# Row maxima that run 18 units ahead of the exponentials, with negated maxima prepared per group of four heads

### What is the reference?

```python
scores = jnp.einsum('bhqd,bhkd->bhqk', qh, kh) * scale       # b=4, h=16, q=k=512
mask = jnp.arange(Lkv)[None, :] <= jnp.arange(Lq)[:, None]
scores = jnp.where(mask[None, None], scores, -jnp.inf)
attn = jax.nn.softmax(scores, axis=-1)
out = jnp.einsum('bhqk,bhkd->bhqd', attn, vh)
...
x = x + jnp.tanh(g_xattn[0]) * _L0_xattn_ref(ctx_1024, _layernorm(x, axis=-1), ...)
x = x + jnp.tanh(g_ffn[0]) * _L0_ffn_ref(_layernorm(x, axis=-1), ...)
```

### What was edited?

The max units run 18 units (LEAD) ahead of the exp units through all batches: 18 stand before the first exp unit, then one follows each exp unit, the last 26 of them in the loop of the last batch. Negating, splitting, transposing, evacuating and loading is done per group of four heads, with two buffers, and the three DMAs are issued by ScalarE in place of SyncE. MINUS_AT is [6, 17, 28, 39]: the transposes of the next group follow exp unit 6 of each group, ScalarE evacuates after exponential 7 and issues the DMAs after exponential 8. Some projections shift by a few units.

```diff
-MAX_FROM = 8
+LEAD = 18
-LN_AT, X2T_AT, NODE_AT = 1, 30, 35
-XT_AT, CT_AT, Q_AT, K_AT = 2, 6, 11, 18
+LN_AT, X2T_AT, NODE_AT = 1, 31, 35
+XT_AT, CT_AT, Q_AT, K_AT = 2, 9, 13, 21
+MINUS_AT = [13 - LEAD + 11 * n for n in range(1, 5)]
...
-        MR = sb("MR", [P, 2, TB, H])
-        MP = sb("MP", [P, TB, 3, H], BF16)
-        MT = sb("MT", [3 * H, S], BF16)
+        MR = sb("MR", [P, 2, TB, HG])
+        MP = sb("MP", [P, 2, TB, 3, HG], BF16)
+        MT = sb("MT", [3 * HG, 2, S], BF16)
...
@@ sync
-            def load_minus_max(b):
-                sp.wait_ge(a_free, turn["m", b] + 1)
-                for n in range(3):
-                    sp.dma_start(QK[ROWS + n:ROWS + n + 1, b % 2, 0, :].rearrange("p (h s) -> p h s", h=H),
-                                 MT[H * n:H * (n + 1), :]).then_inc(mt_in[b % 2], 16)
...
-            load_minus_max(0)
             for s in range(SETS):
                 for n in range(FILLS):
...
-                if b + 1 < B:
-                    load_minus_max(b + 1)
                 if b + 2 < B:
                     bounce_in(b + 2)
@@ scalar
+            def load_minus_max(grp):
+                b, hg = divmod(grp, NG)
+                act.wait_ge(a_free, turn["m", grp] + 1)
+                for n in range(3):
+                    act.dma_start(QK[ROWS + n:ROWS + n + 1, b % 2, 0, HG * S * hg:HG * S * (hg + 1)].rearrange(
+                        "p (h s) -> p h s", h=HG), MT[HG * n:HG * (n + 1), grp % 2, :]).then_inc(mt_in[grp % 2], 16)
...
+                        for m, at in enumerate(MINUS_AT):
+                            if NG * b + m + 1 < NG * B:
+                                if NU * hg + u == at + 1:
+                                    evac_minus_max(NG * b + m + 1)
+                                if NU * hg + u == at + 2:
+                                    load_minus_max(NG * b + m + 1)
...
@@ tensor, exp_unit
+                if n % NU == 0:
+                    pe.wait_ge(mt_in[(NG * b + hg) % 2], 48 * ((NG * b + hg) // 2 + 1))
                 if n == 0:
-                    pe.wait_ge(mt_in[b % 2], 48 * (b // 2 + 1))
@@ tensor, main order
-            for n in range(NU * NG):
+            for n in range(LEAD):
                 max_unit(0, n)
-            minus_max(0)
+                if n == NU + 2:
+                    minus_max(0)
...
                     if n < NU * NG:
                         exp_unit(b, n)
-                    if b + 1 < B:
-                        for m in range(maxima_due(n - 1), maxima_due(n)):
-                            max_unit(b + 1, m)
+                        m = NU * NG * b + n + LEAD
+                        if m < NU * NG * B:
+                            max_unit(m // (NU * NG), m % (NU * NG))
+                    for m, at in enumerate(MINUS_AT):
+                        if n == at and NG * b + m + 1 < NG * B:
+                            minus_max(NG * b + m + 1)
...
-                if b + 1 < B:
-                    minus_max(b + 1)
                 by_token(b, NG - 1)
@@ vector
+            def split_max(grp):
+                b, hg = divmod(grp, NG)
+                dve.wait_ge(max_free, NU * (grp + 1))
+                if grp >= 2:
+                    dve.wait_ge(a_full, turn["m", grp - 2] + 1)
+                m = [MP[:, grp % 2, :, n, :] for n in range(3)]
+                link(nc.vector.tensor_scalar(MR[:, 0], MX[:, b % 2, hg], -1.0, None, ALU.mult))
+                link(nc.vector.tensor_copy(m[0], MR[:, 0]))
+                link(nc.vector.tensor_tensor(MR[:, 1], MR[:, 0], m[0], ALU.subtract))
+                link(nc.vector.tensor_copy(m[1], MR[:, 1]))
+                nc.vector.tensor_tensor(m[2], MR[:, 1], m[1], ALU.subtract).then_inc(mp_ready, 1)
+            def maxima(k):
+                if 0 <= k < NU * NG * B:
+                    take_max(k // (NU * NG), k % (NU * NG))
+                    if k % NU == NU - 1:
+                        split_max(k // NU)
...
-            for k in range(NU * NG):
-                take_max(0, k)
-            split_max(0)
+            for k in range(LEAD):
+                maxima(k)
...
-                    if b + 1 < B:
-                        for m in range(maxima_due(k - 1), maxima_due(k)):
-                            take_max(b + 1, m)
+                    if k < NU * NG:
+                        maxima(NU * NG * b + k + LEAD)
...
-                if b + 1 < B:
-                    split_max(b + 1)
                 normalise(b, NG - 1)
```

More of the change, by code:

```diff
@@ L263, in build @@
         for b in range(B):
[L264 to L269, removed]
+            ahead = b + 2 if b + 2 < B else None
+            if ahead:
+                uses += front(ahead, ["xt"])
+            uses += [("a", ("m", NG * b + 1))]
+            if ahead:
+                uses += front(ahead, ["ct", "q"])
+            uses += [("d", ("t", b, 0)), ("a", ("m", NG * b + 2))]
+            if ahead:
+                uses += front(ahead, ["k"])
+            uses += [("d", ("t", b, 1)), ("a", ("m", NG * b + 3))]
             if b:
                 uses += scores(b - 1)
-            uses += [("d", ("t", b, NG - 2))]
+            uses += [("d", ("t", b, 2))]
             if b + 1 < B:
[L274 to L277, removed]
+                uses += [("a", ("m", NG * b + 4))]
+            uses += [("d", ("t", b, 3))]
+            if ahead:
+                uses += front(ahead, ["v"])
             uses += back(b)
@@ L287, in build @@
         scratch = dict(a=ps_a, d=ps_d)
-        def maxima_due(n):
-            return max(0, min(NU * NG, (n + 1 - MAX_FROM) * NU * NG // (NU * NG - MAX_FROM)))
         def claim(pe, what):
@@ L559, in evac_k, with evac_minus_max @@
                 evac_parts(("k", b, 0), 2, 1)
[L561 to L564, removed]
+            def evac_minus_max(grp):
+                if grp >= 2:
+                    act.wait_ge(mt_in[grp % 2], 48 * (grp // 2))
+                evac(("m", grp), MT[:, grp % 2, :], ps_a[0:3 * HG, 0:S // 2].bitcast(BF16))
+            def load_minus_max(grp):
[4 more added lines that the diff above has]
+                        "p (h s) -> p h s", h=HG), MT[HG * n:HG * (n + 1), grp % 2, :]).then_inc(mt_in[grp % 2], 16)
             def evac_pv(b, hg):
@@ L578, in _ @@
             evac_minus_max(0)
+            load_minus_max(0)
             for b in range(B):
@@ L605, in _ @@
                 evac_pv(b, NG - 1)
-                if b + 1 < B:
-                    evac_minus_max(b + 1)
                 if b:
@@ L771, in pv, with minus_max @@
                 last.then_inc(pv_done, 1)
-            def minus_max(b):
-                pe.wait_ge(mp_ready, b + 1)
-                transposes(("m", b), [MP[:, t, :, :].rearrange("p n h -> p (n h)") for t in range(TB)], identb, BF16)
+            def minus_max(grp):
+                pe.wait_ge(mp_ready, grp + 1)
+                transposes(("m", grp), [MP[:, grp % 2, t, :, :].rearrange("p n h -> p (n h)") for t in range(TB)], identb,
+                           BF16)
             def by_token(b, hg):
```

### What did one profiled run look like?

How to read it: one execution, slowest core, us unless ns; L and a number is a source line. 1 busy time by engine, 2 the same in 40 slices (tenths; PEclk the granted TensorE clock), 3 DMA queues, 4 the chain that set the end, 5 groups by cost and what they waited for, 6 DMA issues and landing times.

```text
span 616.6 us, 9613 instructions
## 1 busy us (share of the span) xinstructions
PE 469.9 (76%) x3104; PEld 296.4 (48%) x3104; DVE 300.9 (49%) x791; ACT 209.4 (34%) x430; POOL 152.4 (25%) x173
## 2 busy tenths in 40 slices
PE   2646785999878798789879732029998888879998
PEld 1423322545554355455544522017777667556666
DVE  4254686267556775468742156303444444423443
ACT  1202000455333433335447400005555455322332
POOL 2071700044003510000000000645346643571000
PEclk9997855899998979989999975559999999979999
DMA  8239581996280200900070380246889998541001
GB/s 246 55 125 182 168 173 64 336 326 210 55 154 27 77 1 4 205 1 2 1 205 5 69 140 0 85 148 195 282 270 303 290 277 261 170 118 59 26 27 43
DMA packets 64678, 82.99 MB, mean 135 GB/s; under 512 B 6854, under 2 KB 59827, under 8 KB 64435
## 3 DMA queue, kind: packets, MB, share of 16 engines
q1 hardware_dynamic: 58188, 69.43, 41.2%
q0 software_dynamic: 4608, 12.59, 6.4%
q10 hardware_dynamic: 1834, 0.36, 0.3%
HBM read 55.20 MB, written 39.06 MB: 153 GB/s over the span
## 4 chain that ended last, share of the span: by engine, by line
PE 59%; DVE 18%; issue 7%; DMA 4%; POOL 3%; ACT 3%; ACTq 3%; SPq 2%; DVEq 1%; POOLq 0%
DVE MX L1066 6%; PE ps_max L729 6%; PE ps_pv L767 6%; PE ps_exp L749 5%; PE ps_max L938 4%; PE ps_max L897 4%; PE ps_a L910 3%; PE ps_d L664 3%; PE ps_d L910 3%; PE ps_exp L882 3%; PE ps_a L957 3%; PE ps_a L692 3%; POOL xs_dram L485 2%; PE ps_d L692 2%; PE ps_d L957 2%
## 5 line engine op out<-in xcount | busy, mean ns | idle before, releaser
L1066 DVE TENSOR_REDUCE MX<-ps_max 128x1 f32<-128x384 f32 (+3 forms) x176 | 108.4, 639 | 54.0 <-PE ps_max L733 51.7
L588 ACT ACTIVATE PT<-ps_exp 128x512 f32<-128x512 f32 (+1 forms) x176 | 93.0, 563 | 113.9 <-PE ps_exp L754 111.9
L485 POOL DMA_INDIRECT xs_dram<-XS,POSI x48 | 46.5, 968 | 212.9 <-DVE POSI L1231 169.1
L729 PE MATMUL ps_max<-QK 96*128 96x128 bf16 (+3 forms) x256 | 73.1, 345 | 17.0 <-DVE MX L1066 12.6
L749 PE MATMUL ps_exp<-QK 99*128 99x512 bf16 (+3 forms) x256 | 64.0, 313 | 5.2 <-DMA QK<-MT 4.1
L457 POOL TENSOR_TENSOR Q<-Q,PARTS 128x512 f32<-128x512 f32 x16 | 18.5, 1154 | 153.3 <-ACT PARTS L536 152.5
L882 PE MATMUL ps_exp<-ident,PT 128*128 128x128 f32 x186 | 30.2, 284 | 30.3 <-DMA PT<-xs_dram 30.3
L1250 DVE COPY PT<-QK 128x128 f32 x93 | 18.5, 245 | 71.1 <-PE ps_max L897 58.0
L620 ACT ACTIVATE PT<-ps_exp 128x512 f32<-128x512 f32 (+1 forms) x48 | 28.0, 584 | 62.5 <-PE ps_exp L882 61.6
L733 PE MATMUL ps_max<-maskb,identb 128*128 128x128 bf16 x256 | 48.8, 246 | 0.0
L767 PE MATMUL ps_pv<-PT,VA 128*32 128x128 f32 (+3 forms) x512 | 47.2, 453 | 0.0
(11 more groups left out here) (169 smaller groups left out, 737.6 us busy)
## 6 DMA issues: line engine op xcount, KB each, us to landing
QK<-parts_dram SPq DMA_DIRECT2D x48, 256.0 KB, 7.2
PT<-xs_dram SPq DMA_DIRECT2D x45, 256.0 KB, 4.1
ys_dram<-PARTS SPq DMA_DIRECT2D x45, 256.0 KB, 3.5
parts_dram<-PARTS SPq DMA_DIRECT2D x16, 384.0 KB, 2.5
xs_dram<-in_x_dram SPq DMA_DIRECT2D x3, 1920.0 KB, 25.5
X<-in_x_dram SPq DMA_DIRECT2D x4, 512.0 KB, 9.8
out_dram<-X SPq DMA_DIRECT2D x16, 128.0 KB, 1.7
XS<-in_ctx_dram SPq DMA_DIRECT2D x3, 512.0 KB, 4.9
```

Of the source, the lines that this page charges most:

```text
L485: nc.gpsimd.indirect_dma_start(out=xs_dram[s][:, :], out_offset=bass.IndirectOffsetOnAxis(ap=POSI[:, c:c + 1], axis=0), in_=XS[:, t, :], i ...
L588: nc.scalar.activation(PT[:, grp % 2, heads[0]:heads[-1] + 1, START[j]:START[j] + w], ps_exp[:, k % EXP_BANKS, 0:w * len(heads)].rearrange ...
L729: nc.tensor.matmul(ps[:, a, :], q_of(b, HG * hg + h, ROWS, P * i, P * (i + 1)), k_of(b, HG * hg + h, ROWS, 0, w), start=(a == 0), stop=Fal ...
L1066: nc.vector.tensor_reduce(MX[:, b % 2, hg, i, heads[0]:heads[-1] + 1], ps_max[:, k % MAX_BANKS, 0:w * len(heads)].rearrange("p (h s) -> p ...
```

### How fast was the old version?

| | before |
|---|---|
| median of 3 runs | 613.97 us (612.5 to 637.28) |
| profiled execution, its own time | 618.55 us |
| span of its profile | 616.6 us |
| PE, DVE, ACT busy | 469.9, 300.9, 209.4 us |
| max units: reductions on DVE (L1066) | x176, mean 639 ns, 54.0 us idle before them |
| exponentials on ACT (L588) | x176, mean 563 ns, 113.9 us idle before them |
| max matmuls on PE (L729) | x256, 17.0 us idle before them |
| attention's exp loops | from 107.5 to about 350 us |

### Faster or slower?

The kernel now needs 6.0% more time.

The changed kernel takes about 650 us where the kernel before takes 613: a ratio of 1.0605, 95% interval 1.0558 to 1.0651. It is slower, by some 37 us. Some executions were granted a lower clock and took longer; the times compared here are those of the others. The two profiled executions lie 27 us apart (618.55 and 645.98 us).

What follows compares the result with a forecast made beforehand. VectorE and TensorE taking turns, with nothing else on the path, bound the stretch being shortened. Terms 23 + 7 + 4 - 9 - 3 - 4 - 8 - 3 gave 7 us gained: 607 us, range 590 to 624.

Steps and rivals of the forecast that it cites:

- The steady group loads: Each group's load lands 4.0 us after evacuation, needed after about 3.3 us: 0.7 us of wait in 12 groups, 8 us lost.
- The fill beside the first loads: At the start, filling the row buffers now overlaps the first groups' loads: 3 us lost.
- The first exponential: At the start, only 18 max units stand ahead and the first group's load lands at about 84 us: 23 us gained.
- The 26 max units displaced into the last batch's loop: They run in the last batch's loop, which held none: 8 to 12 us of TensorE come back, say 9 lost.
- The waits and the clock: Two projection waits and most of the clock dip near them go, with 26 units of slack: 7 us gained in all.
- two waits of max matmuls for projections: Loading a batch's projections back has 26 units of slack instead of 8, so both waits, 5.0 us together, go.
- The dip of the clock: Near the projection waits, 0.83 of full clock in one ten-microsecond stretch; most goes, within the 7 us for waits and clock.
- The boundaries between batches: At three boundaries the wait for a whole batch's split goes: about 4 us gained.
- The 3 us for transposes and 4 us for splits: New costs: 12 more transposes, 3 us; 12 more splits on VectorE, 4 us of which reach TensorE.
- The way to slower: 15 group loads each hold TensorE 2.5 us, ScalarE's issues delay exponentials: 37 us, so 633; over 2% slower, chance 0.18.

### Why was the prediction wrong?

It forecast 607 us, slightly faster, within 590 to 624; the changed kernel took about 650, a ratio of 1.0605 (1.0558 to 1.0651) to the kernel before. The main cause is that a lead of 18 units is too short for the way of each group's negated maxima: with 20 in place of 18 and nothing else altered, the ratio fell to 1.0165, some 27 us less. The second is that the fill of the row buffers, six DMAs that write about 12 MB, now runs beside the loads of the first groups: with the fill alone held back the kernel took 633.2 us in one execution, about 18 us less. With both put right it took 604.7 us, 0.9825 of before, a gain of 10 us where the forecast had 7. The steps that failed are the sizes of these two costs, and besides them, by less, the gain from waits and clock.

**The steady group loads, forecast at 0.7 us in each of 12 groups, 8 us.** This was mis-sized: 27 to 29 us by the runs. The visible wait was near the forecast (5.0 us in six groups of the last two batches, 0.8 each), and from such waits I expected two more units to bring 6 to 10 us; they brought 28. The error lay in taking that wait for the whole cost of the short lead. The last maxima of a group are taken behind the first units of the group before it, so load, first unit, maxima, split, transposes, evacuation and load again form a closed loop. In the trace it took 12.3 us a turn, from a first exp matmul at 291.02 us to the next at 303.32, and TensorE was busy for 11.2 us of it, VectorE for 9.4 and ScalarE for 6.6. The turn before took 12.4 us with TensorE busy for 10.35; with 20 units ahead it took 10.6 us with the same 10.35. Between 265 and 380 us VectorE waited 19.1 us for max matmuls. Such idle time stands under many names, of which the wait for the load is one. Issuing the loads two exponentials earlier without moving the maxima took the kernel with the held-back fill from 1.031 to 1.018 of before (633.2 to about 622 us, on two chips), and the transposes then waited 10.8 us for the split: lateness of the loads is shown for 8 to 11 of the 28 us. For the rest the closed loop is the likely reason, since two more units ahead move the split as well. But they also change which max unit follows which exp unit, and in one loop of four the granted clock rose with them (0.94 to 1.00, some 3 us); no run tells these apart.

**The fill beside the first loads, forecast at 3 us.** Mis-sized too: about 18 us, and 15 us by the end of the last exponential in the traces (363.1 in place of 377.9 us). The second group's load took 16.09 us from its last issue to its landing, where later ones took 1.70, and TensorE stood for 14.7 us; with the fill held back that wait was gone. The kernel before, with the load of batch 0's negated maxima taken out from ahead of the fill and issued by ScalarE, lost 2.49% (1.0249) and its load landed in 11.4 to 16.4 us instead of 2.2. That load had been issued by SyncE just ahead of the fill; moving it to ScalarE's queue also took away the order that kept the two apart. The Trainium skill, DMA: Bandwidth & Descriptors, section Rules for kernel authors, says that spreading DMAs over the issuing engines doesn't help bandwidth because they run on the same 16 DMA engines and interleave; the 16.09 us beside the fill agree that another issuing engine is no separate path.

**The first exponential, forecast 23 us sooner.** 19.7 us in the trace (108.3 to 88.6 us). The first load took 7.60 us, and it waited 7.5 us also where no fill was in flight; the loads of the next batch's projections had gone out just ahead of it, and no run held these back.

**The 26 max units displaced into the last batch's loop, forecast at 9 us.** Right: with them left out the kernel with the held-back fill took 624.5 us in place of 633.2. But the last batch's loop grew by 15.5 us, from 31.6 to 47.1, and without those units it still took 41.2. They account for 6 us of that growth; 9.6 us are left for what else the loop then holds, the preparation of three groups and a granted clock of 0.92 in place of 1.00, which no run tells apart.

**The waits and the clock, forecast to give back 7 us.** The forecast counted two waits of max matmuls for projections, 5.0 us together. They were one, before the matmul (2.41 us) and before its weight load (2.58 us), in batch 2's loop; it went, so about 2.4 us. The dip of the clock that the forecast placed near these waits was some 65 us away, in batch 1's loop, behind a wait of 1.86 us for VectorE's reductions, and it did not go: in the changed kernel TensorE waited 2.23 us for a reduction and was then granted 0.61 and 0.54 of full speed from 224 to 232 us. The loops of batches 1 and 2 grew, from 64.2 to 68.6 and from 48.4 to 54.0 us. The boundaries between batches lost 2.1 us of the 4 forecast. The 3 us for transposes and 4 us for splits were not measured by themselves.

**The way to slower.** The forecast named it: group loads that hold TensorE for 2.5 us each, 633 us, with a chance of 0.18 for slower. The place was right, but it was priced by the wait in one spot and not by the turn of the loop, and the fill had no price of its own in it.

### What carries over to other kernels?

When work is cut into smaller pieces that each pass through several engines and a DMA, follow one piece from its source to the source of the next, and compare that turn with the time that the engines need per piece; choose the lead by the whole turn. Here the wait at its last step, 0.8 us a group, understated what the short lead cost, and two more units of lead, of a batch's 44, were worth over 4%. Keep a small load that others wait for out of flight with a bulk transfer, or ahead of it: moved to another engine's queue, the load here lost the order that had kept it ahead.

### What did the runs show of the hardware?

Three loads of 4 KB each landed 1.70 us after the last issue on an idle DMA side, and 16.09 us after it beside the fill, while the DMA engines moved 335 GB/s. Three loads of 16 KB each landed 2.1 to 2.2 us after their issue when SyncE issued them just ahead of the fill, and 11.4 to 16.4 us after it when ScalarE issued them beside the fill. I had expected the small loads to slip in between. The Trainium skill, DMA: Bandwidth & Descriptors, section Queues, rings and completion order, says that a DMA's semaphore increment is a strongly ordered write that lands only after every earlier write of that DMA engine, across its queues. The delays fit that, since the fill's writes would then count as earlier ones; no run here separates it from plain sharing of the engines.

ScalarE's issue of one such DMA took 0.58 us, as SyncE's did, so three of them held it for 1.8 us a group; with 20 units ahead this cost nothing that the waits show.
